# A four-layer graph network on one core: in the edge MLP, TensorE's one-hot sums placed three groups behind its edge products, VectorE's adds four, and the node work one step later

## What was changed

Eight lags of `mlp_pass` grow by one, and `mlp_units` follows. TensorE sums group s-3 at step s, where it summed s-2; VectorE adds group s-4 into `acc_t`, where it added s-3; every node piece of TensorE, VectorE and ScalarE stands one step later, and so does `tab` for the units that are not late. The pieces that prepare weights in the first steps keep their places. No instruction, buffer or semaphore is added or removed, and SyncE's and GpSimd's lists are the same but for the step at which SyncE stores a unit's table.

```diff
-NORMED_AT = 14
+NORMED_AT = 15
...
-        joined = one.at + 7 if one else 0
-        late = late or two is None or joined + 3 > two.at + 2 or two.at + 2 >= sh.NG or joined <= unit.at + NORMED_AT
+        joined = one.at + 8 if one else 0
+        late = late or two is None or joined + 3 > two.at + 3 or two.at + 3 >= sh.NG or joined <= unit.at + NORMED_AT
...
-                     (fold_gates, WEIGHTS_FIRST + 6), (join, 6), (inner_factors, 8), (node_affine, 9), (residual, 11), (outer_factors, 13)]
+                     (fold_gates, WEIGHTS_FIRST + 6), (join, 7), (inner_factors, 9), (node_affine, 10), (residual, 12), (outer_factors, 14)]
...
-                drive(sh, [(pre, 0), (add, 3), (scale, 1)], steps)
+                drive(sh, [(pre, 0), (add, 4), (scale, 1)], steps)
...
-                weave(sh, [(inner_normalise, 9, True), (outer_normalise, NORMED_AT, True), (lambda unit: copy_new(unit, True), OfTable(1), True), (square, 0, False),
-                           (inner_root, 7, True), (outer_root, 12, True), (gelu, 1, False), (node_gelu, 10, True), (gates, OfTable(2), True), (copy_x, 2, True)])
+                weave(sh, [(inner_normalise, 10, True), (outer_normalise, NORMED_AT, True), (lambda unit: copy_new(unit, True), OfTable(1), True), (square, 0, False),
+                           (inner_root, 8, True), (outer_root, 13, True), (gelu, 1, False), (node_gelu, 11, True), (gates, OfTable(2), True), (copy_x, 3, True)])
...
-                        (lambda unit: turn_x(unit, fast), 2), (lambda unit: multiply(unit, fast, 0), 4), (lambda unit: multiply(unit, fast, 1), 5),
+                        (lambda unit: turn_x(unit, fast), 3), (lambda unit: multiply(unit, fast, 0), 5), (lambda unit: multiply(unit, fast, 1), 6),
...
-                drive(sh, [(edges, 0), (add_up, 2)], pieces(True))
+                drive(sh, [(edges, 0), (add_up, 3)], pieces(True))
```

## What the kernel has to compute

```python
def _L1_gnn_ref(x, edge_index, edge_attr, W1, b1, g1, be1, W2, b2, Wu, bu, gu, beu):
    row, col = (edge_index[0], edge_index[1])
    msg_in = jnp.concatenate([x[row], edge_attr], axis=-1)      # 128 + 32 columns
    h = msg_in @ W1 + b1                                        # 256 columns
    h = jax.nn.gelu(_layernorm(h, g1, be1), approximate=False)
    msg = h @ W2 + b2
    agg = jax.ops.segment_sum(msg, col, num_segments=x.shape[0])
    u = jnp.concatenate([x, agg], axis=-1) @ Wu + bu
    u = jax.nn.gelu(_layernorm(u, gu, beu), approximate=False)
    return u + x
```

## Baseline

| | |
|---|---|
| median of 3 runs | 4461.45 us (4461.0 to 4473.84) |
| the profiled execution's own time | 4461.82 us |
| its span in the trace | 4460.0 us |
| the edge MLP's gathers, first and last start | 1123.8 and 2162.8 us |
| VectorE's first and last add of an edge product (L1801) | 1142.6 and 2195.3 us |
| mean granted TensorE clock over the span | 0.742 of full speed |

### Its profile

How to read it: one execution, slowest core, us unless ns; L and a number is a source line. 1 busy time by engine, 2 the same in 40 slices (tenths; PEclk the granted TensorE clock), 3 DMA queues, 4 the chain that set the end, 5 groups by cost and what they waited for, 6 DMA issues and landing times. The chain is left out here.

```text
span 4460.0 us, 56253 instructions
## 1 busy us (share of the span) xinstructions
PE 3146.6 (71%) x16012; PEld 2888.6 (65%) x16012; DVE 2848.8 (64%) x6627; ACT 1257.4 (28%) x3297; POOL 3166.8 (71%) x3336
## 2 busy tenths in 40 slices
PE   5777777777688888888835665566665777777775
PEld 4666667666577777777735565565554666666665
DVE  5555555555699899988845656665653555655655
ACT  0010100111588888888710000000000111111111
POOL 5777777775677777777457777777744777777775
PEclk7666666676799999999857788777886666665666
DMA  6555555554555555555222222222213444444442
GB/s 180 162 169 170 170 166 170 170 166 123 175 170 170 176 173 170 174 172 173 87 57 56 62 59 59 62 59 59 61 36 93 112 114 111 111 114 111 112 116 67
DMA packets 283706, 548.19 MB, mean 123 GB/s; under 512 B 108090, under 2 KB 163133, under 8 KB 283374
## 3 DMA queue, kind: packets, MB, share of 16 engines
q0 software_dynamic: 119664, 283.58, 24.9%
q1 hardware_dynamic: 156798, 256.65, 17.7%
q10 hardware_dynamic: 6912, 4.13, 0.3%
HBM read 469.23 MB, written 74.85 MB: 122 GB/s over the span
## 5 line engine op out<-in xcount | busy, mean ns | idle before, releaser
L864 POOL DMA_INDIRECT rows<-gat_table,src_i x1662 | 1571.4, 945 | 522.9 <-issue 521.4
L1169 PE MATMUL p_adc<-adw,hot_t 128*128 128x8 f32 x3328 | 641.0, 330 | 500.9 <-DVE hot_t L904 500.6
L1766 POOL DMA_INDIRECT rows<-mlp_table,src_i x831 | 787.0, 947 | 289.1 <-issue 287.6
L1169 PEld LDWEIGHTS p_adc<-adw,hot_t 128*128 128x128 f32 x3328 | 626.3, 289 | 563.4 <-DVE hot_t L904 561.8
L1326 POOL DMA_INDIRECT rows<-gated_table,src_i x831 | 785.2, 945 | 281.9 <-issue 280.0
L1177 PE MATMUL p_sum<-rows,hot 128*128 128x133 f32 x3328 | 750.8, 413 | 3.9 <-DVE rows L930 3.9
L1551 PE MATMUL p_sum<-hot,rows 128*128 128x192 f32 x1664 | 423.2, 427 | 446.1 <-DVEq L1376 421.5
L1177 PEld LDWEIGHTS p_sum<-rows,hot 128*128 128x128 f32 x3328 | 707.0, 315 | 5.0 <-DVE rows L930 4.8
L1551 PEld LDWEIGHTS p_sum<-hot,rows 128*128 128x128 f32 x1664 | 389.6, 260 | 472.8 <-DVE hot L1366 395.8
L2044 PE MATMUL p_sum<-hot,rows 128*128 128x128 f32 x3328 | 453.0, 301 | 159.0 <-ACT rows L1959 158.9
L2044 PEld LDWEIGHTS p_sum<-hot,rows 128*128 128x128 f32 x3328 | 438.1, 215 | 191.1 <-ACT rows L1959 189.8
(11 more groups left out here) (293 smaller groups left out, 3492.4 us busy)
## 6 DMA issues: line engine op xcount, KB each, us to landing
drow<-in_dst_rows SPq DMA_DIRECT2D x208, 512.0 KB
hot_table<-hot SPq DMA_DIRECT2D x104, 512.0 KB
hot<-hot_table SPq DMA_DIRECT2D x104, 512.0 KB, 4.0
rows<-gat_table,src_i POOLq DMA_INDIRECT x1662
eat<-in_edge_t SPq DMA_DIRECT2D x104, 128.0 KB, 4.1
rows<-mlp_table,src_i POOLq DMA_INDIRECT x831
rows<-gated_table,src_i POOLq DMA_INDIRECT x831, 2.5
gat_table<-tab SPq DMA_DIRECT2D x23, 274.0 KB, 3.6
```

Source lines behind the costliest of these rows:

```text
L864: pool.indirect_dma_start(out=rows[:, n % RING, t, :], out_offset=None, in_=net.gat_table[:, :], in_offset=bass.IndirectOffsetOnAxis(ap=ne ...
L1169: end = nc.tensor.matmul(p_adc[k][:, t, 0:2 * H], hot_t[:, k, t * P:(t + 1) * P], adw[:, half, :], start=True, stop=True)
L1766: pool.indirect_dma_start(out=rows[:, n % RING, t, :], out_offset=None, in_=net.mlp_table[:, :], in_offset=bass.IndirectOffsetOnAxis(ap=ne ...
```

## On the chip

Change in run time: -0.64%.

The changed kernel takes 4434.5 us (median of 4 runs, 4434.15 to 4439.85) against 4462.36 us before (4461.0 to 4473.84, 4 runs): a ratio of 0.9936, 95% interval 0.9923 to 0.9948. Its profiled execution took 4434.64 us, with a span of 4432.9 us, 27.1 less than before.

A forecast was written before the change was run, and what follows sets the result against it. VectorE was taken to wait for TensorE's products, held behind the sum, with gathers the next limit. Last pre 25.2 us earlier plus 1.7 us at the end made 26.9 us out of 4461.8: 4435 us, range 4427 to 4446.

The forecast's parts named there:

- What bounds the kernel before: One phase: VectorE waits 44.0 us in the steady part for TensorE's product, held behind a sum that waits for the GELU.
- the chain theory: Kernel before, two extra matmuls per group: the product is on the pace-setting path, so 51 to 93 us more.
- Sum one step later on TensorE: TensorE's products get a 3.7 us margin, so 44.0 us leave VectorE's path (40 to 50); the start's 19.5 us stay.
- Pieces one step later: Node pieces of all units: nothing costs more; gate products may wait for `copy_new`, 0 to 3 us per unit, not counted.
- VectorE's path and the gathers' path: Last pre: 2150.2 without the waits, but gathers allow 2167.0 at earliest; with the last steps 2169.0, 25.2 us earlier.
- The end of the phase: After the last pre: 0.9 us saved up to the last GELU, 0.8 us on ScalarE, 1.7 us together (+4 to -3).
- Sum: Whole kernel: 25.2 + 1.7 = 26.9 us out of 4461.8, giving 4434.9 us, ratio 0.994.
- Gathers that do not bind: Rival, chance 0.03: gathers run ahead, so all 44 us show, up to 60 with the start's waits: 4400 to 4418.
- TensorE as the bound through its clock: Rival, chance 0.04, every step: at a clock of 0.66 TensorE needs 12.5 us per group, about 4700 us.
- The argument from the matmuls' widths: Against the clock falling as in the attention layer: matmuls here are 128 and 256 columns wide, not 8.
- The `eat` load behind the `hot` load: Rival, chance 0.07: SyncE's `eat` load, issued one product ahead, lands after over 12 us; VectorE still waits, 4450 to 4465.
- the Trainium skill's rule: Against the change: waiting once per iteration starts TensorE cold each time, so it would lose time in every step.

## Review

### Why the prediction was right, step by step

*What bounds the kernel before.* Right. The chain VectorE, GELU, sum, product set the pace (work added on either engine lengthened the phase: 39.6 and 30.7 us), and the gathers had slack (nothing gained by fewer). The 39.6 us lay below the chain theory's window of 51 to 93.

*Sum one step later on TensorE.* The 44.0 us went, to 1.3, and the 19.5 us at the start stayed (18.7). But the step put all of this down to the sum's place. The sum alone gives 16.6 of 26.3 us, sum and add without the pieces 13.4. The node pieces must move with them, and the add may not fall two steps behind. That it must also leave the sum's own step is seen only in the 20.5 us that it waits there, not in a time. The margin of 3.7 us "even for the shortest step" was too large as well: it leaves out the node products ahead of the edge products. The rows above show 1.7 us in one step, and 0.9 us more of products per group brought 9.6 us of waits back.

*Pieces one step later.* The line "nothing costs more" is right. But the prediction gave this move no gain either, and without it the phase takes 1039.3 us against 1026.4. The wait I looked for, gate products for `copy_new`, is small (4.4 us in all). The one I did not name is larger: `turn_new` (L2106) waits 26.2 us, 9 times, for the join just ahead of it. It costs nothing, because the buffer of the next products comes free at about the same time.

*VectorE's path and the gathers' path.* Right in kind: the last pre is set by the gathers, and fewer gathers shorten the phase by 15.1 us, where the sum had 17 to 19. One term was too large: from a group's last gather to the pre that waited for it I took 4.2 us, from the start of the phase. In the steady part of the changed kernel 21 of the 29 waits have 2.7 to 2.9 us and the other eight up to 4.1. The last wait, of group 101, has 2.8:

```profile
2144.62 0.94 POOL L1766 DMA_INDIRECT rows<-mlp_table,src_i  x1 [0.30 <-issue]
```

```profile
2147.44 2.35 DVE L1801 TENSOR_TENSOR rows<-rows,p_pre 128x1024 f32<-128x1024 f32 x2 [0.60 <-DMA rows<-mlp_table,src_i]
```

From there VectorE's own two steps, 20.4 us, lead to the last pre at 2167.83, where the sum said 2169.0: 1.4 us less for the landing, 0.4 less for the two steps, and 0.6 more because the last gather began at 2163.35. The first of the 29 waits is at 1435.8 us: up to then no gather was late for VectorE, presumably because its waits at the start of the phase had left it behind them.

*The end of the phase.* From the last pre to the last piece it took 58.7 us, against 59.2: 0.5 us gained where I had 1.7. The last rows of TensorE and ScalarE there:

```profile
2178.72 1.64 PE L2044 MATMUL p_sum<-hot,rows 128*128 128x128 f32 x8 [4.24 <-DVEq L1824]
```

```profile
2184.59 1.91 ACT L1959 ACTIVATE rows<-rows 128x2048 f32<-128x2048 f32 x1 [4.25 <-DVE rows L1809]
...
2226.48 0.31 ACT L2011 ACTIVATE stage<-curve,half_col 128x16 f32<-128x16 f32 x1
```

The last GELU comes 16.8 us behind the last pre, not the 16.4 of my 0.9 saved. Then the two last sums wait for the adds of the groups two before them, the two buffers again: 5.1 us in all, most of it beside ScalarE's work.

*Sum.* The last pre came 26.3 us earlier where I had 25.2, the end gave 0.5 where I had 1.7; the two errors, 1.1 and 1.2 us, cancel. 26.9 us forecast, 27.2 between the two profiled executions (4461.82 and 4434.64). That the total agrees to 0.3 us is luck; that the gathers stop the gain at about 26 us of the 44 is not. And a forecast for the whole change could not show that the split among its three parts was wrong.

*The rivals.* Gathers that do not bind: refuted by the run with fewer of them. TensorE as the bound through its clock: the mean granted clock was 0.93 from 1222 to 2150 us (0.94 before), and ten products for eight were hidden. The argument from the matmuls' widths was too simple: the attention layer has 3328 matmuls 8 columns wide (L1169), but also 3328 that are 133 wide (L1177). The `eat` load behind the `hot` load: TensorE never waits for it in the steady part. As for the Trainium skill's rule (TensorE: Matmul & The Clock Gate, section "HAM oscillation — how this bites in real kernels"), the trace agrees as far as that the slow stretch follows the idle time. It fell on the edge products now: mean 426 ns, 383 before. It did not come in every step (the products of 1557.54 took 3.62 us, those of 1568.99 took 6.67), and it cost nothing here, since even more work on TensorE was hidden.

### What to carry to other kernels

In a program that is written out in steps, a consumer's lag has a window and not only a minimum. The sum must stand late enough that its input is long ready. Its reader stands best one step behind it: in the same step it waited for the result (20.5 us, though no run shows what that alone costs), and two behind, with two buffers, TensorE waited for the buffer (here some 120 us more than the kernel before). When one stage moves, move with it all that waits for it, and ask of every moved wait what is queued behind it.

Before counting a removed wait as gained, look for the next pace: here GpSimd's gathers, at 10.01 us per group, were only 0.2 us faster than VectorE's 10.21. That is most of why 44 us of waits gave 26 in this phase: with one gather in eight left out, 15.1 us of the missing 17.7 came.

### What the runs showed of the hardware

The slow stretches of TensorE's clock moved with the idle time. One of them in the changed kernel: TensorE had waited 2.89 us for VectorE, turned a unit's new x in 0.63 us and waited 0.75 us again. The edge products that followed, those of 1568.99 in the timeline above, took 6.67 us where others took 3.62. Their first 3.1 us in the columns of the earlier trace rows; the granted clock, 0.50, is the level of 1.2 GHz:

```profile
1568.90:1572.00 3.10, 3.01 (x7) 2.50 (x8) 2.90 (x7) 2.99 (x15) 2.19 (x4) 0.50 0.40 120
```

In the kernel before, the sum that had waited 3.88 us for the GELU took 5.46 us; sums that had not waited took 3.73 in the changed kernel. In the steady part (1222 to 2150 us) of the changed kernel:

```profile
L2027 PE MATMUL p_pre<-w1e,eat 128*128 128x256 f32 x1510 | 401.5, 426 | 75.9 <-DVE rows L1801 75.6
L2044 PE MATMUL p_sum<-hot,rows 128*128 128x128 f32 x3008 | 351.0, 275 | 0.0
```

The sums went from 301 ns to 275, the edge products, which now stand behind the idle time, from 383 to 426. In these runs the work that followed a wait paid for the lower clock, so it is best that this be work with slack. In the same way more work on TensorE cost less than its own time in the kernel before: 0.9 us per group added, about 0.4 us of the sums given back.
